# A transformer layer on one core: the first half's queries are fetched ahead of the second half's store

## The chip, the cores and the metric

The kernel runs on one core of a Trainium2 chip. The metric is the device time of one execution in microseconds (us); lower is better. A NeuronCore has five engines that run their own instruction streams and meet at semaphores: TensorE (PE, matrix products; PEld is its weight load), VectorE (DVE), ScalarE (ACT), GpSimd (POOL) and SyncE (SP). In this kernel SP issues every transfer; sixteen DMA engines carry them out.

## The reference

Input x is [4, 512, 256]: 4 batches of 512 tokens. One layer, in f32:

```python
x = x + _layernorm(attention(_layernorm(x), w_qkv, b_qkv, w_out, b_out))
x = x + _layernorm(ffn(_layernorm(x), W1, W2, W3))

# attention: 16 heads of 16, causal
qkv = x @ w_qkv.T + b_qkv
q = rope(q, pos); k = rope(k, pos)
attn = softmax(where(causal, -inf, q @ k.T * 16 ** -0.5))
out = (attn @ v) @ w_out.T + b_out

# ffn: 256 -> 1024 -> 256, with a Walsh-Hadamard transform of the hidden layer
hidden = fwht(silu(x @ W1.T) * (x @ W3.T))
out = hidden @ W2.T
```

## The kernel before, in words

The four batches follow one another, and each is a pipeline of stages. While batch b goes through the rest of its attention and its feed-forward, the queries and keys of batch b+1 are made and its first scores are computed. A product of f32 values is split into three products of a high and a low part (`triple`, L250), so each operand exists twice, as high and low.

**Queries and keys.** Four tiles of 128 tokens are multiplied with the weights (`qkv`), rotated by their position (rope; the sum of the two halves is `rotate`, L866) and transposed on PE (`turn_qk`, L383). ACT takes the high part of the transposed tile to `qk_s` (L597) and DVE the low part (L840). The score product needs queries and keys in another layout (heads stacked along the partitions, high and low beside each other), and that change of layout goes through scratch memory, `qk_scratch`. SP does it in `pack_qk`, in two halves of 256 tokens:

- `send(half)`, L274: two stores to scratch, 512 KB each, one waiting for the high and one for the low parts of that half;
- `fetch_k(half)`, L285: six fetches of keys, 128 KB each, after both stores of the half have landed;
- `fetch_q(half)`, L291: three fetches of queries, 256 KB each.

The order of these is a flag for each call, `EARLY_SEND`: its first entry is for batch 0, its second for batches 1 to 3.

```python
send(0)
fetch_k(0)
sp.wait_ge(S["v_done"], b * TILES + TILES)
if early_send:
    send(1)
    fetch_q(0)
else:
    fetch_q(0)
    send(1)
fetch_k(1)
fetch_q(1)
```

The wait for `v_done` (the last value product of the four tiles, L374) is there because the normed input `xt` lies in the same memory as `q_t`.

**Score units.** Before the exponentials, the maximum of every row of scores is found in units: four heads of the first query tile (128 keys each), two heads of the second (256 keys), one head of the third (384) and of the fourth (512). A unit is a few products on PE (`score_unit`, L411) and one masked maximum per head on DVE (L879). The first unit of a batch waits on `qk_in` for all nine fetches of the first half; the first unit with 384 keys waits on `qk_in_late` for the nine fetches of the second half. For batch 0 the units stand in the start of the program, for batches 1 to 3 among the feed-forward products of the batch before, in an order written out in `UNITS_AFTER`: first 36 products of W1 and W3, then a unit, then six products, and so on. PE takes its instructions in that order, so a unit that waits holds back every product behind it.

**Feed-forward.** For each of eight slices of the hidden layer: products with W1 and W3 (`up`), silu on ACT (L629), the product of the two on DVE (L957), high and low part on ACT (L635) and POOL (L762), and the product with W2 (`down`).

Of the kernel before, what the change touches and what calls it, by code (L numbers as in the profile page):

```python
# [133 lines left out]
FIRST_W2_PARTS = [14, 19]  # L134
ROOT_AFTER = 5

EARLY_SEND = (False, True)

NORMS = {"x": range(4), "y0": range(2), "y1": range(2, 4), "h0": range(2), "h1": range(2, 4),
         "z0": range(2), "z1": range(2, 4)}  # L140
# [3 lines left out]
def layer_kernel(nc, x, w_qkv, b_qkv, w_out, b_out, w1, w3, w2, rope, hadamard, eye, mask, selector, out):  # L144
    ctx = ExitStack()
    with ctx:
# [109 lines left out]
        def _(sp):  # L256
            def load_x(b):
                xv = x[bass.ds(b * TOKENS, TOKENS), :].rearrange("(t p) d -> p t d", p=P)
                sp.dma_start(xa[:, :, :], xv).then_inc(S["x_in"], 16)

            def load_xr(b):
                xv = x[bass.ds(b * TOKENS, TOKENS), :].rearrange("(t p) d -> p t d", p=P)
                sp.dma_start(xr, xv).then_inc(S["xr_in"], 16)
# [43 lines left out]
            def store(b):  # L307
                for half in range(2):
                    tiles = slice(2 * half, 2 * half + 2)
                    sp.wait_ge(S["final"], b * TILES + 2 * half + 2)  # L310
                    ov = out[bass.ds(b * TOKENS + half * (TOKENS // 2), TOKENS // 2), :].rearrange("(t p) d -> p t d", p=P)
                    sp.dma_start(ov, y[:, tiles, :]).then_inc(S["out_sent"], 16)
# [17 lines left out]
            sp.wait_ge(S["zeroed"], 2)  # L330
            pack_qk(0, EARLY_SEND[0])
            load_x(1)
            sp.wait_ge(S["split_l"], 4)
            load_xr(0)
            pack_qk(1, EARLY_SEND[1])
            for b in range(1, BATCHES - 1):
# [3 lines left out]
                load_xr(b)  # L340
                pack_qk(b + 1, EARLY_SEND[1])
            store(BATCHES - 2)
# [739 lines left out]
```

## Time and profile before

| | |
|---|---|
| median of 2 runs | 519.13 us (516.46 to 521.8) |
| the profiled execution | 519.06 us, of which the span is 517.3 us |
| PE busy | 420.7 us, 81% of the span |
| DVE, ACT, POOL busy | 282.1, 209.9 and 162.1 us |
| TensorE clock granted, mean | 0.913 of full speed |
| moved by DMA | 32.76 MB, mean 63 GB/s |

The span is the time from the first to the last instruction of the profiled execution; 1.8 us lie around it. Busy shares are means over stages that differ, so the table alone does not say what a wait in one stage costs. A clock of 1.00 is the upper of TensorE's two levels, 2.4 GHz, and 0.50 the lower, 1.2 GHz.

### The profile page before, as it was taken

The numbers are of one execution on the slowest core, as the hardware profiler recorded it, in microseconds if no ns is written. First come the engines' busy times: TensorE is split into PE (matmuls) and PEld (weight loads), VectorE is DVE, ScalarE is ACT, GpSimd is POOL, SyncE is SP. The second block draws the span as 40 slices with busy tenths as digits, with TensorE's granted clock in tenths as the row PEclk, the third lists the DMA queues.
The fourth block names the chain that finished last, engine by engine and source line by source line (L and its number), as shares of the span: only waits on it lengthen the run. The fifth ranks groups of instructions, "written<-read, shape, count | busy, mean of one in ns | idle before, by whom it ended". The sixth has DMA issues, their size and how long they took to land.

```text
span 517.3 us, 7874 instructions
## 1 busy us (share of the span) xinstructions
PE 420.7 (81%) x2880; PEld 349.0 (67%) x2880; DVE 282.1 (55%) x936; ACT 209.9 (41%) x302; POOL 162.1 (31%) x280
## 2 busy tenths in 40 slices
PE   1679687988669998988579988987679998957993
PEld 1569545557569976557579975566679875447992
DVE  7555594146716678246636686267436783173114
ACT  5444415843402317833312238823313239622222
POOL 4225002524402215624312127515122226412322
PEclk9989855999779999999789999999779999996996
DMA  8559700000792001100891002002960002000001
GB/s 234 192 137 196 157 1 0 3 1 0 155 234 61 1 1 42 42 0 1 188 226 37 1 1 81 1 1 75 208 124 1 3 0 82 2 1 1 1 0 42
DMA packets 31751, 32.76 MB, mean 63 GB/s; under 512 B 2400, under 2 KB 30816, under 8 KB 31712
## 3 DMA queue, kind: packets, MB, share of 16 engines
q1 hardware_dynamic: 31712, 32.25, 26.2%
q8 instruction: 23, 0.38, 0.3%
q14 instruction: 16, 0.13, 0.1%
HBM read 21.76 MB, written 10.49 MB: 62 GB/s over the span
## 4 chain that ended last, share of the span: by engine, by line
PE 56%; DVE 14%; DMA 10%; issue 8%; ACT 7%; SPq 3%; POOL 1%; DVEq 0%; ACTq 0%; POOLq 0%
PE ps L250 29%; PE ps L423 8%; PE ps L437 7%; DMA q_t<-qk_scratch 6%; PE ps L411 6%; ACT probs L623 5%; DVE masked_scores L879 3%; DMA qk_scratch<-qk_s 2%; SPq L291 2%; DMA raw_bias<-in_b_out 1%; PE ps L465 1%; DVE qk_s L840 1%; DVE xy L941 1%; DVE stats_h L826 1%; SPq L285 1%
## 5 line engine op out<-in xcount | busy, mean ns | idle before, releaser
L879 DVE CUSTOM_DVE_ANT_0 masked_scores<-ps,mask_row 128x128 bf16<-128x128 f32 (+3 forms) x256 | 114.4, 488 | 62.6 <-PE ps L411 61.7
L250 PE MATMUL ps<-xt,w_s 128*128 128x256 f32 x768 | 115.4, 301 | 0.0
L250 PEld LDWEIGHTS ps<-xt,w_s 128*128 128x128 f32 x768 | 110.1, 209 | 0.5
L411 PE MATMUL ps<-k_t,q_t 96*128 96x128 f32 (+3 forms) x256 | 77.4, 382 | 20.3 <-DMA q_t<-qk_scratch 14.7
L762 POOL TENSOR_TENSOR hid_s<-gate,hid_s 128x512 fp32r<-128x512 f32 x32 | 41.0, 1282 | 155.0 <-ACT hid_s L635 155.0
L623 ACT ACTIVATE probs<-ps 128x1280 f32<-128x1280 f32 x64 | 76.6, 1246 | 12.3 <-PE ps L423 10.9
L411 PEld LDWEIGHTS ps<-k_t,q_t 96*128 96x128 f32 x256 | 47.2, 215 | 34.4 <-DVE maxima L879 17.2
L423 PEld LDWEIGHTS ps<-q_t,k_t 128*128 128x128 f32 x256 | 45.7, 202 | 33.9 <-ACT probs L623 17.4
L423 PE MATMUL ps<-q_t,k_t 128*128 128x512 f32 (+3 forms) x256 | 58.0, 354 | 6.9 <-ACT probs L623 5.3
L250 PE MATMUL ps<-w_s,hid_s 128*128 128x256 f32 x384 | 60.0, 296 | 2.5 <-POOL hid_s L762 2.5
L629 ACT ACTIVATE gate<-ps 128x512 f32<-128x512 f32 x32 | 19.1, 596 | 100.2 <-PE ps L250 100.2
L250 PEld LDWEIGHTS ps<-w_s,hid_s 128*128 128x128 f32 x384 | 55.2, 202 | 3.8 <-POOL hid_s L762 2.9
L886 DVE COPY o_t<-ps 128x512 f32<-128x512 f32 x16 | 11.1, 691 | 72.6 <-PE ps L437 72.2
L957 DVE TENSOR_TENSOR gate<-gate,ps 128x512 f32<-128x512 f32 x32 | 21.9, 685 | 44.6 <-ACT gate L629 44.6
L778 POOL TENSOR_SCALAR_AFFINE_SELECT probs<-probs 128x384 f32<-128x384 f32 x64 | 34.7, 542 | 34.9 <-ACT probs L623 34.0
L437 PE MATMUL ps<-probs,v_t 128*32 128x128 f32 (+3 forms) x512 | 43.6, 441 | 0.9 <-POOL probs L781 0.9
L250 PE MATMUL ps<-wqkv_s,q_t 128*128 128x512 f32 (+1 forms) x192 | 41.3, 353 | 3.5 <-DVE bias_s L1014 3.5
L756 POOL TENSOR_TENSOR rot_s<-qk_b,rope_t 128x256 f32<-128x256 f32 x32 | 25.7, 823 | 49.0 <-ACT qk_b L613 41.1
L250 PEld LDWEIGHTS ps<-wqkv_s,q_t 128*128 128x128 f32 x192 | 31.9, 198 | 8.4 <-issue 3.9
L635 ACT ACTIVATE hid_s<-gate 128x512 fp32r<-128x512 f32 x32 | 20.2, 631 | 27.8 <-DVE gate L957 26.6
L597 ACT ACTIVATE xt<-ps 128x256 fp32r<-128x256 f32 x32 | 11.8, 383 | 44.7 <-PE ps L474 33.0
L383 PE MATMUL ps<-ident,rot 128*128 128x128 f32 x64 | 11.2, 301 | 21.7 <-DVE rot L866 21.7
(99 smaller groups left out, 480.1 us busy)
## 6 DMA issues: line engine op xcount, KB each, us to landing
qk_scratch<-qk_s SPq DMA_DIRECT2D x16, 512.0 KB, 4.7
k_t<-qk_scratch SPq DMA_DIRECT2D x48, 128.0 KB, 4.3
q_t<-qk_scratch SPq DMA_DIRECT2D x24, 256.0 KB, 7.1
xa<-in_x SPq DMA_DIRECT2D x4, 512.0 KB, 8.5
xy<-in_x SPq DMA_DIRECT2D x4, 512.0 KB, 3.6
out<-xy SPq DMA_DIRECT2D x8, 256.0 KB, 2.2
o_t<-in_w SPq DMA_DIRECT2D x1, 1024.0 KB, 10.0
raw_w<-in_w SPq DMA_DIRECT2D x1, 1024.0 KB, 8.6
```

Source lines behind the costliest of these rows:

```text
L250: ins = eng.matmul(o, lhs(i), rhs(j), start=first and n == 0, stop=last and n == 2, skip_group_check=skip)
L411: ins = pe.matmul(o[:, i * keys:(i + 1) * keys], q_t[0:QK_ROWS, h // 2, qt * P:qt * P + P], k_t[0:QK_ROWS, h, 0:keys], start=(i == 0), sto ...
L423: ins = pe.matmul(ps[:, col // 512, col % 512:col % 512 + n], k_t[:, h, kt * P:kt * P + P], q_t[:, h // 2, kt * P:TOKENS], start=(kt != 3) ...
L437: ins = pe.matmul(ps[32 * j:32 * j + 32, 6 + g % 2, kt * P:TOKENS], v_t[:, kt, h, :], probs[:, h % PROBS, KEY_COL[kt]:KEY_COL[kt] + TOKENS ...
L623: act.activation(probs[:, h % PROBS, :], src, ACT.Exp, scale=SCALE).then_inc(S["exp_done"], 1)
L629: act.activation(gate[:, a % 2, :], bank(2 * (a % 2)), ACT.Silu).then_inc(S["silu_done"], 1)
L635: act.activation(hid_s[:, a % 2, 0, :], gate[:, a % 2, :], ACT.Copy).then_inc(S["hid_h"], 1)
L756: ins = pool.tensor_tensor(o[:, :, e, :], src[:, :, 1 - e, :], tab[:, 1, e, :].unsqueeze(1).broadcast_to([P, 2 * HEADS, HALF]), ALU.mult)
L762: pool.tensor_tensor(hid_s[:, a % 2, 1, :], gate[:, a % 2, :], hid_s[:, a % 2, 0, :].bitcast(F32), ALU.subtract).then_inc(S["hid_l"], 1)
L778: pool.affine_select(out=v, in_=v, compare_op=ALU.is_ge, fill=0.0, base=0, pattern=[[0, 3], [1, P]], channel_multiplier=-1)
L879: ins = dve.tensor_tensor_reduce(masked_scores[:, SCORE_NO[n] % 2, i * keys:(i + 1) * keys], ps[:, banks[n], i * keys:(i + 1) * keys], mas ...
L957: dve.tensor_tensor(gate[:, n % 2, :], gate[:, n % 2, :], bank(2 * (n % 2) + 1), ALU.mult)\
```

## The change

The second entry of `EARLY_SEND` becomes False, so batches 1 to 3 take the order that batch 0 has already: the three fetches of the first half's queries are issued right behind the six of its keys, and the two stores of the second half after them.

```diff
-EARLY_SEND = (False, True)
+EARLY_SEND = (False, False)
```

On SP's queue this stands three times alike, once in each of batches 1, 2 and 3; the piece of batch 1, with what each row waits for (`qk_scratch` is the scratch memory, `k_t` and `q_t` the keys and queries as the scores read them):

```order
 L285 DMA k_t<-qk_scratch 16x8x256 [waits s_scratch_in]
 L285 DMA k_t<-qk_scratch 16x8x256 x5
-L274 DMA qk_scratch<-qk_s 128x4x256 [waits s_qk_h,s_v_done]
+L291 DMA q_t<-qk_scratch 32x8x256 [waits s_v_done]
+L291 DMA q_t<-qk_scratch 32x8x256 x2
+L274 DMA qk_scratch<-qk_s 128x4x256 [waits s_qk_h]
 L274 DMA qk_scratch<-qk_s 128x4x256 [waits s_qk_l]
-L291 DMA q_t<-qk_scratch 32x8x256 x3
 L285 DMA k_t<-qk_scratch 16x8x256 [waits s_scratch_in_late]
 L285 DMA k_t<-qk_scratch 16x8x256 x5
```

The three query fetches have moved ahead of the two stores, and the wait for `v_done` stands on the first of them instead of on the first store.

PE's queue is the same in both kernels. Its instructions at the place where it meets these transfers in batch 1 (`w_s` is a feed-forward weight, `hid_s` the hidden layer; the name `xt_65` is the normed input of the feed-forward):

```order
L250 MATMUL ps<-xt_65,w_s 128x256 [waits s_xt2_l]
L250 MATMUL ps<-xt_65,w_s 128x256 x23
L411 MATMUL ps<-k_t,q_t 128x128 [waits s_qk_l,s_qk_in]
L411 MATMUL ps<-k_t,q_t 128x128 x3
L250 MATMUL ps<-xt_65,w_s 128x256 x6
L411 MATMUL ps<-k_t,q_t 128x128 x4
L250 MATMUL ps<-xt_65,w_s 128x256 x6
```

Nothing moved here: the first score unit still stands behind the same feed-forward products, and the same products behind it.

And where PE meets the second half's fetches, also unchanged:

```order
L250 MATMUL ps<-w_s,hid_s 128x256 x11
L411 MATMUL ps<-k_t,q_t 128x384 [waits s_maxed,s_qk_in_late]
L250 MATMUL ps<-xt_65,w_s 128x256 [waits s_hidden]
L250 MATMUL ps<-xt_65,w_s 128x256 x5
L411 MATMUL ps<-k_t,q_t 128x384 [waits s_maxed]
```

The first unit with 384 keys is the one instruction group that waits for `qk_in_late`.

## Rows read from the trace of the kernel before

**Rows 1.** Who PE waited for, whole span: total us, times, longest

```profile
PE ps L411 <- DMA q_t<-qk_scratch: 14.7, 4, 4.3
```

**Rows 2.** The page's part 4, the chain's shares by line

```profile
PE ps L250 29%; PE ps L423 8%; PE ps L437 7%; DMA q_t<-qk_scratch 6%; PE ps L411 6%; ACT probs L623 5%; DVE masked_scores L879 3%; DMA qk_scratch<-qk_s 2%; SPq L291 2%; DMA raw_bias<-in_b_out 1%; PE ps L465 1%; DVE qk_s L840 1%; DVE xy L941 1%; DVE stats_h L826 1%; SPq L285 1%
```

**Rows 3.** The chain in order of time: start, us, what; batches 0 and 1

```profile
50.85 7.21 DMA q_t<-qk_scratch
...
142.18 8.71 DMA q_t<-qk_scratch
```

**Rows 4.** PE's timeline, batches 1 to 3: start, us, line, operands, [idle before it]

```profile
129.15 0.66 PE L383 MATMUL ps<-ident,rot 128*128 128x128 f32 x4 [1.58 <-DVE rot L866]
...
131.98 0.28 PE L374 MATMUL ps<-bias_s,sixty_fourth 128*128 128x256 f32 x1
...
150.93 1.11 PE L411 MATMUL ps<-k_t,q_t 96*128 96x128 f32 x4 [4.33 <-DMA q_t<-qk_scratch]
...
169.70 0.34 PE L411 MATMUL ps<-k_t,q_t 96*128 96x384 f32 x1
...
264.84 0.66 PE L411 MATMUL ps<-k_t,q_t 96*128 96x128 f32 x4 [3.02 <-DMA q_t<-qk_scratch]
...
377.72 0.67 PE L411 MATMUL ps<-k_t,q_t 96*128 96x128 f32 x4 [3.33 <-DMA q_t<-qk_scratch]
```

**Rows 5.** SP's timeline, issues of transfers: start, us for all, line, operands, count

```profile
33.55 2.71 SPq L285 DMA_DIRECT2D k_t<-qk_scratch  x6
36.30 2.58 SPq L291 DMA_DIRECT2D q_t<-qk_scratch  x3
38.92 1.00 SPq L274 DMA_DIRECT2D qk_scratch<-qk_s  x2
47.16 2.69 SPq L285 DMA_DIRECT2D k_t<-qk_scratch  x6
...
135.41 2.69 SPq L285 DMA_DIRECT2D k_t<-qk_scratch  x6
138.90 1.06 SPq L274 DMA_DIRECT2D qk_scratch<-qk_s  x2
...
250.75 2.69 SPq L285 DMA_DIRECT2D k_t<-qk_scratch  x6
...
261.24 2.67 SPq L285 DMA_DIRECT2D k_t<-qk_scratch  x6
263.95 1.42 SPq L291 DMA_DIRECT2D q_t<-qk_scratch  x3
...
362.93 2.69 SPq L285 DMA_DIRECT2D k_t<-qk_scratch  x6
```

**Rows 6.** Third query fetch: batch 0, issued 37.26; batch 2, late half (last: us to landing)

```profile
q_t<-qk_scratch SPq DMA_DIRECT2D x1, 256.0 KB, 7.3
q_t<-qk_scratch SPq DMA_DIRECT2D x1, 256.0 KB, 9.0
```

**Rows 7.** Stretches: length, PE, PEld, DVE, ACT, POOL busy, clock, DMA share, GB/s

```profile
136.40:142.00 5.60, 3.94 (x18) 3.52 (x19) 3.15 (x7) 2.21 (x6) 0.00 (x0) 0.54 1.09 157
142.00:145.00 3.00, 3.00 (x20) 3.00 (x20) 0.00 (x0) 0.00 (x0) 0.00 (x0) 0.72 1.09 370
145.00:148.00 3.00, 1.60 (x14) 1.40 (x12) 0.69 (x1) 1.23 (x2) 0.73 (x1) 1.00 1.04 214
```

**Rows 8.** The same view, for the clock: three stretches of units, and two others

```profile
150.93:169.70 18.77, 18.52 (x129) 18.32 (x130) 11.43 (x67) 4.55 (x9) 2.89 (x4) 0.83 0.44 85
264.84:282.21 17.37, 17.13 (x130) 16.93 (x131) 11.44 (x67) 4.55 (x9) 2.90 (x4) 0.90 0.54 102
377.72:396.66 18.94, 18.69 (x130) 18.49 (x130) 11.43 (x67) 4.55 (x9) 2.87 (x4) 0.82 0.30 58
...
58.00:62.00 4.00, 3.89 (x19) 3.89 (x20) 0.57 (x2) 0.00 (x0) 0.00 (x0) 0.57 0.64 200
126.00:130.00 4.00, 2.42 (x17) 2.05 (x16) 3.71 (x11) 1.14 (x3) 1.65 (x4) 1.00 0.00 0
```

## The prediction

> **What bounds the kernel now.** I read the chain of waits first: 29% of the span is the split products of L250, and a single transfer, the fetch of queries into `q_t`, holds another 6% [rows 2]. So TensorE is the bound in most stages, and what delays it there moves the end. The list of whom PE waited for names that fetch four times, 14.7 us in all [rows 1]. The chain in order of time shows the four places: the long piece ahead of a score unit, 7.21 us in batch 0 and 8.71 us in batch 1 [rows 3]. In PE's timeline three of the four waits are those of the first score unit of batches 1, 2 and 3: 4.33, 3.02 and 3.33 us [rows 4]. The fourth, the remaining 4.0 us, is batch 0's, and it is another wait: its third query fetch was issued at 50.85 [rows 3], behind the keys issued at 47.16 [rows 5], which makes it the late half. Batch 0 has the new order already and does not change.
>
> That the gain reaches the end is read from the stage behind the wait: from the first unit to the first unit with 384 keys PE is busy 18.52 of 18.77, 17.13 of 17.37 and 18.69 of 18.94 us [rows 8]. A wait taken away ahead of such a stretch moves all of it forward.
>
> **What the change removes: the store from ahead of the queries.** In batch 1 the DMA engines ran through SP's transfers in the order of issue, which the rates show: 157 GB/s while the keys (768 KB) came in, then 370 GB/s for about 3 us, which is the two stores (1 MB), then 214 GB/s for the queries [rows 7]. The queries stood behind about 2.8 us of stores (1.05 MB at 370 GB/s).
>
> How early they will land now I take from batch 0, where the trace shows the new order itself. There the first keys were issued at 33.55, and the third query fetch, issued at 37.26, landed 7.3 us later, at 44.6 [rows 5, 6]: 11.0 us after the first keys. In batches 1 to 3 the same distance, from the first keys' issue to the start of the first unit, is 150.93 - 135.41 = 15.5, 264.84 - 250.75 = 14.1 and 377.72 - 362.93 = 14.8 us [rows 4, 5]. PE was ready for the unit at 146.60, 261.82 and 374.39 (start less idle time). With 11.0 us the queries are there at 146.4, 261.75 and 373.9: ahead of PE each time, so all of 4.33 + 3.02 + 3.33 = 10.7 us goes. Bounds: the slowest landing that I find for such a block of nine fetches is the late half of batch 2, whose third query fetch, the last of the three issued from 263.95 to 265.37, began near 264.9 and took 9.0 us, that is to 273.9, or 12.7 us after its first keys at 261.24 [rows 5, 6]; but those were issued while other queries were still on their way, as the first half's will not be. With 12.7 us a wait of 1.5, 1.6 and 1.2 us would be left, 4.3 in all. Taking only the 2.8 us of stores off would leave 1.5, 0.2 and 0.5, 2.2 in all. I take none left, by batch 0, the only row with this order; the bound is 6.4 to 10.7 us of gain.
>
> **What goes with the wait: half the clock.** After each of the three waits PE runs for some microseconds at the lower of its two levels. Over the stretches from the first unit to the first with 384 keys the granted clock is 0.83, 0.90 and 0.82 [rows 8]. These stretches hold the same work, and 18.77 x 0.17 + 17.37 x 0.10 + 18.94 x 0.18 = 3.2 + 1.7 + 3.4 = 8.3 us is what full clock would give back; take the 3.2, 1.7 and 3.4 off and all three come to 15.5 to 15.6 us. Batch 0 shows the same after its wait of 4.0 us: 0.57 over the next four microseconds [rows 8]. A short wait does not do it: with 1.58 us idle ahead of a transpose the clock stayed at 1.00 [rows 4, 8]. So without the wait, or with the 1.5 us that the bounds leave, I expect full clock and 8.3 us. Bounds: nothing, if the clock falls in that place for a reason other than this idle time, to 3 x 3.4 = 10.2 us, if the executions that make up the median mostly fall for as long as in batches 1 and 3. I take 8.3.
>
> Why the price differs between three like waits (1.7 against 3.4 us) the rows do not say. The Trainium skill (TensorE: Matmul & The Clock Gate, Part 1) says that the monitor of PE's activity is free-running, its phase unrelated to the kernel's. By that rule the term is a draw in each execution, between 3 x 1.7 = 5.1 and 3 x 3.4 = 10.2 us by the rows above, where the one profile gives 8.3; the differing clocks of the three stretches agree with it.
>
> **What the change adds and moves.** Nothing is added: the same eleven transfers per half. The wait for `v_done` now stands on the first query fetch. The value product it stands for starts at 131.98 and takes 0.28 us, and the keys ahead of it in the queue are issued until 138.1 [rows 4, 5], so this wait costs nothing; in batch 1 SP is even free 0.8 us before the store could go (138.90). What is moved back is the late half. The stores now follow the queries' issue (2.58 us for three in batch 0), and the second keys wait for the stores to land. In batch 0, in this order, the second keys were issued 47.16 - 33.55 = 13.6 us after the first, and the late queries landed at 50.85 + 7.21 = 58.06, 24.5 us after them [rows 3, 5]. Put onto 135.41, 250.75 and 362.93 that is 159.9, 275.3 and 387.4. The unit that needs them stands 15.6 us behind the first unit at full clock, so at 146.60 + 15.6 = 162.2, 277.4 and 390.0 if the whole gain is had. That leaves 2.1 to 2.6 us in hand: hidden, but the next thing to come late. If the late block takes 12.7 us instead of batch 0's 58.06 - 47.16 = 10.9, 0.3 to 0.8 us are left. Behind the late half stands only the load of x for the batch after, which comes about 2 us later (before, the keys of the late half were issued at 146.86, and 13.6 us after 135.41 is 149.0); its first reader is in the next iteration, past the end of this feed-forward, so I cost it at nothing.
>
> **The sum.** The profiled execution took 519.06 us, almost the median of the two runs shown (519.13), so no correction is due. 519.06 - 10.7 - 8.3 = 500.1 us.
>
> **Rivals.** *The wait goes, the clock falls all the same.* From 136.4 to 145 PE already runs largely at the lower level (0.54 and 0.72 [rows 7]) and the clock comes back just ahead of the units; it might go down again in their lighter work. For it: nothing but that closeness. Against it: batch 2's stretch recovered in the midst of the units. Then 519.06 - 10.7 = 508.4, or 512.7 with the wait's upper bound left.
>
> *The queries do not come earlier.* If the sixteen engines run unevenly, the landing is set by the slowest of them and not by what stands ahead: between the end of the bytes and the unit's start there were more microseconds in batch 1 (15.5) than in batch 2 (14.1). Then the waits stay as they are, and the time with them: about 517 to 519. Against it stands batch 0 with its 11.0. The Trainium skill (DMA: Bandwidth & Descriptors, Queues, rings and completion order) states the rule behind this rival: data descriptors carry no barrier, and completion is not first in, first out for an issuing engine. By that rule alone the place in the queue would promise nothing; batch 0's 11.0 us against 14.1 to 15.5 speaks against it here.
>
> *The wait moves to the late half, and the kernel gets slower.* The unit with 384 keys would then stand where the first unit stood. The price of a wait of w us there is w, and up to 3.4 us of clock, as the wait of 4.0 us in batch 0 shows. A stage gains (10.7 + 8.3) / 3 = 6.3 us, so it loses as soon as w + 3.4 is over 6.3, w over 2.9: the late queries would have to land 2.3 + 2.9 = 5.2 us after the 159.9 that I work out, that is after 165. With w = 6.5, landing at 168.7 in batch 1, each stage would lose 3.6 us: 530 us. For it: the stores' landing, the keys and the queries now stand one behind the other with no slack inside. Against it: batch 0 ran the same chain in 24.5 us.
>
> **How the numbers follow.** A measurement of this kernel can tell about 2%, 10.4 us, from no change; 2% faster is 508.7. Chances: the forecast, 500 us, 0.56; its own range is 496 to 507: 4.3 us more for the wait's bound, 2.5 less for stretches that all fell by 3.4, and the 2.7 us to either side by which the two runs of before lie from their median. The clock falls all the same, 508 to 513, 0.18. The queries come no earlier, or the late half eats most of the gain, 513 to 521, 0.18. Slower, around 530, 0.08. The range, 496 to 515, holds the first two cases and a part of the third. Faster by over 2%: the forecast and half of the second, 0.65; slower 0.08; the rest, 0.27, within.
>
> **What would show it.** In the new profile PE's waits for `q_t` would be batch 0's 4.0 us alone, or that and rests of up to 1.6 us; SP's timeline would have the query fetches right behind the keys at +2.7 us; the first unit would follow the first keys after 11.2 to 11.5 us, where PE itself is ready; the clock over the stretches of units would be near 1.00 and each of them near 15.6 us. A wait of PE at the first unit with 384 keys in batches 1 to 3 would show that the late half has no slack. I am wrong if the first unit still starts over 13 us behind the first keys, or if that new wait is over 2 us.

## The result, and the profile after

| | before | changed |
|---|---|---|
| median | 518.35 us, 10 runs (515.94 to 523.88) | 501.54 us, 11 runs (500.83 to 503.20) |
| the profiled execution | 519.06 us, span 517.3 | 502.13 us, span 500.4 |
| clock granted, mean | 0.913 | 0.923 |

The ratio is 0.9679, with a 95% interval of 0.9654 to 0.9704: 3.2% faster. Forecast was 500.1 us, with a range of 496 to 515.

Whom PE waited for, after, and the chain's shares by line from part 4 of the page:

```profile
PE ps L411 <- DMA q_t<-qk_scratch: 5.3, 3, 4.6
...
PE ps L250 29%; PE ps L423 8%; PE ps L437 7%; DMA qk_scratch<-qk_s 6%; PE ps L411 5%; ACT probs L623 5%; DMA q_t<-qk_scratch 5%; DVE masked_scores L879 3%; SPq L285 2%; DMA raw_bias<-in_b_out 2%; PE ps L465 2%; SPq L291 1%; DVE xy L941 1%; DVE stats_h L826 1%; DVE maxima L879 1%
```

Of 14.7 us of waiting for the queries [rows 1], 5.3 are left, and 4.6 of them are one wait, batch 0's. In the chain, the store to scratch, 2% before [rows 2], now holds 6%: the path through the late half has moved up. PE's timeline shows each place (start, us, line, operands, idle before it): the first row is batch 0, then first unit and first unit with 384 keys of batches 1, 2 and 3.

```profile
58.70 0.69 PE L411 MATMUL ps<-k_t,q_t 96*128 96x384 f32 x1 [4.57 <-DMA q_t<-qk_scratch]
...
146.68 0.66 PE L411 MATMUL ps<-k_t,q_t 96*128 96x128 f32 x4
...
162.92 0.44 PE L411 MATMUL ps<-k_t,q_t 96*128 96x384 f32 x1 [0.23 <-DMA q_t<-qk_scratch]
...
255.57 0.66 PE L411 MATMUL ps<-k_t,q_t 96*128 96x128 f32 x4 [0.46 <-DMA q_t<-qk_scratch]
...
271.42 0.34 PE L411 MATMUL ps<-k_t,q_t 96*128 96x384 f32 x1
...
363.97 0.56 PE L411 MATMUL ps<-k_t,q_t 96*128 96x128 f32 x4
...
379.70 0.34 PE L411 MATMUL ps<-k_t,q_t 96*128 96x384 f32 x1
```

Where 4.33, 3.02 and 3.33 us stood ahead of the first units [rows 4], there are now 0, 0.46 and 0; a wait of 0.23 us is new, at the late half of batch 1. That is 10.7 - 0.7 = 10.0 us less. The stretches from first unit to first unit with 384 keys, in the view of rows 8 (clock, DMA share and GB/s at the end):

```profile
146.68:162.92 16.24, 15.77 (x130) 15.36 (x129) 11.40 (x68) 5.40 (x11) 4.26 (x5) 1.00 0.87 175
255.57:271.42 15.85, 15.61 (x129) 15.40 (x130) 11.25 (x67) 4.67 (x10) 4.18 (x5) 1.00 0.90 180
363.97:379.70 15.73, 15.49 (x131) 15.29 (x130) 11.33 (x68) 5.18 (x10) 4.17 (x5) 1.00 0.70 127
```

The clock is 1.00 in all three, and they take 47.6 us (the new wait of 0.23 left out) instead of 55.1 [rows 8]: 7.5 us less. Batch 0's wait is 0.6 us longer than in the profile of before (4.57 against 4.0). 10.0 + 7.5 - 0.6 = 16.9 us, which is the difference of the two profiled executions, 519.06 - 502.13; the stretches in between differ by 0.5 us at most, to either side, and cancel.

SP's timeline shows the new order, and what became of the late half:

```profile
135.69 2.69 SPq L285 DMA_DIRECT2D k_t<-qk_scratch  x6
138.42 1.42 SPq L291 DMA_DIRECT2D q_t<-qk_scratch  x3
139.88 1.00 SPq L274 DMA_DIRECT2D qk_scratch<-qk_s  x2
150.58 2.69 SPq L285 DMA_DIRECT2D k_t<-qk_scratch  x6
```

The queries are issued right behind the keys; the second keys, which in batch 2 of before were issued 10.5 us after the first (250.75 and 261.24 [rows 5]), now follow 14.9 us after them in batch 1 and 14.4 in batches 2 and 3. The DMA rates of the same place, and the store's piece of the chain there (start, us, what):

```profile
143.00:146.00 3.00, 3.00 (x24) 3.00 (x24) 0.00 (x0) 0.60 (x1) 0.00 (x0) 0.88 1.13 220
146.00:148.70 2.70, 2.70 (x24) 2.59 (x23) 1.78 (x10) 0.63 (x1) 1.27 (x1) 1.00 1.03 350
148.70:151.30 2.60, 2.60 (x24) 2.60 (x24) 2.37 (x18) 0.63 (x2) 0.02 (x1) 1.00 0.05 18
...
149.00:150.00 1.00, 1.00 (x11) 1.00 (x10) 0.77 (x9) 0.60 (x1) 0.00 (x0) 1.00 0.08 28
150.00:151.00 1.00, 1.00 (x11) 1.00 (x10) 1.00 (x8) 0.00 (x0) 0.00 (x0) 1.00 0.01 4
151.00:152.00 1.00, 1.00 (x10) 1.00 (x10) 1.00 (x10) 0.63 (x1) 0.02 (x1) 1.00 0.34 95
```

```profile
140.38 10.19 DMA qk_scratch<-qk_s
```

The queries (220 GB/s) now run ahead of the stores (350 GB/s). Behind the stores the sixteen engines do almost nothing for 2.6 us (share 0.05), but the stores are not over at 148.70: from 149 on the share of 0.08 is little more than one engine of sixteen (0.06), which goes on with its part until about 150.2. The stores land at 150.57 (140.38 + 10.19), and the second keys are issued at once, at 150.58; their first bytes move at about 151.5. So about 1.3 us pass without bytes, and ahead of them about 1 us with one engine at work. The landing records of the trace say the same: fifteen engines had landed their part by 149.51, the last at 150.57. Before, the queries' transfer filled this time.

The Trainium skill (DMA: Bandwidth & Descriptors, Anatomy of one DMA — SWDGE (gpsimd) path) puts about 2.0 us of fixed cost on a transfer of that path, most of it the receipt of the last write, heaviest for HBM. For these stores, which SP issues, the trace shows less: about 0.4 us from the last bytes at about 150.2 to the landing at 150.57. Most of the 1.9 us between 148.70, where the other engines are done or nearly so, and the second keys' issue (150.58) is the one late engine.

### The profile page after: what moved, and what is told of

It reads as the page before. It is cut to its first block, busy times and chain, and to the rows that moved or that the text cites. A ratio compares the mean times of both kernels' runs of the same rounds, so it can differ in the third digit from the quotient of the medians.

```text
span 500.4 us, 7871 instructions
## 1 busy us (share of the span) xinstructions
PE 413.8 (83%) x2880; PEld 342.2 (68%) x2880; DVE 281.5 (56%) x936; ACT 210.0 (42%) x302; POOL 162.1 (32%) x280
## 3 DMA queue, kind: packets, MB, share of 16 engines
q1 hardware_dynamic: 31712, 32.25, 28.1%
## 4 chain that ended last, share of the span: by engine, by line
PE 55%; DVE 12%; DMA 12%; issue 7%; ACT 7%; SPq 4%; POOL 1%; DVEq 0%; ACTq 0%; POOLq 0%
PE ps L250 29%; PE ps L423 8%; PE ps L437 7%; DMA qk_scratch<-qk_s 6%; PE ps L411 5%; ACT probs L623 5%; DMA q_t<-qk_scratch 5%; DVE masked_scores L879 3%; SPq L285 2%; DMA raw_bias<-in_b_out 2%; PE ps L465 2%; SPq L291 1%; DVE xy L941 1%; DVE stats_h L826 1%; DVE maxima L879 1%
## 5 line engine op out<-in xcount | busy, mean ns | idle before, releaser
L250 PE MATMUL ps<-xt,w_s 128*128 128x256 f32 x768 | 112.5, 296 | 0.0
L250 PEld LDWEIGHTS ps<-xt,w_s 128*128 128x128 f32 x768 | 107.3, 204 | 0.5
L411 PE MATMUL ps<-k_t,q_t 96*128 96x128 f32 (+3 forms) x256 | 74.8, 369 | 10.8 <-DMA q_t<-qk_scratch 5.3
L623 ACT ACTIVATE probs<-ps 128x1280 f32<-128x1280 f32 x64 | 76.6, 1247 | 12.2 <-PE ps L423 11.1
L411 PEld LDWEIGHTS ps<-k_t,q_t 96*128 96x128 f32 x256 | 44.2, 200 | 24.8 <-DVE maxima L879 17.1
L250 PE MATMUL ps<-w_s,hid_s 128*128 128x256 f32 x384 | 57.5, 287 | 2.5 <-POOL hid_s L762 2.5
L250 PEld LDWEIGHTS ps<-w_s,hid_s 128*128 128x128 f32 x384 | 52.8, 193 | 3.8 <-POOL hid_s L762 2.9
L886 DVE COPY o_t<-ps 128x512 f32<-128x512 f32 x16 | 11.1, 691 | 72.4 <-PE ps L437 72.0
## 6 DMA issues: line engine op xcount, KB each, us to landing
o_t<-in_w SPq DMA_DIRECT2D x1, 1024.0 KB, 10.2
```

What stands on the lines that cost most here:

```text
L250: ins = eng.matmul(o, lhs(i), rhs(j), start=first and n == 0, stop=last and n == 2, skip_group_check=skip)
L411: ins = pe.matmul(o[:, i * keys:(i + 1) * keys], q_t[0:QK_ROWS, h // 2, qt * P:qt * P + P], k_t[0:QK_ROWS, h, 0:keys], start=(i == 0), sto ...
L623: act.activation(probs[:, h % PROBS, :], src, ACT.Exp, scale=SCALE).then_inc(S["exp_done"], 1)
```

## The experiments

Times are compared as ratios to the kernel before on the same chip, since the chips differ a little: its median was 521.74 us beside the first four below, 521.42 beside the next three and 518.56 beside the last two.

**One batch alone.** The flag becomes a list of four, with the new order in batches 0 and 1.

```diff
-EARLY_SEND = (False, True)
+EARLY_SEND = (False, False, True, True)
...
-                pack_qk(b + 1, EARLY_SEND[1])
+                pack_qk(b + 1, EARLY_SEND[b + 1])
```

> The new order in batch 1 alone; batches 2 and 3 keep the old one. My theory is that each batch gains by itself what its own trace rows show: in batch 1 the wait ahead of the first unit (4.33 us before, now 0.2 in front of a later unit) and the clock of the stretch behind it (18.77 us before, 16.0 now), 4.1 + 2.8 = 6.9 us, so about 511.5 us, ratio 0.987, with waits for q_t of 3 to 3.4 us left in batches 2 and 3. Rival: the gain is not local but comes of how the whole run falls against the clock; then the time is anywhere between 502 and 518 and the two remaining waits say nothing about it.

Measured: 515.66 us, ratio 0.9876 (0.9815 to 0.9938), where 0.987 was expected. PE's timeline, and the stretches, of batch 1 in the new order and of batches 2 and 3, which kept the old one:

```profile
148.79 0.66 PE L411 MATMUL ps<-k_t,q_t 96*128 96x128 f32 x4
...
259.23 0.66 PE L411 MATMUL ps<-k_t,q_t 96*128 96x128 f32 x4 [1.64 <-DMA q_t<-qk_scratch]
...
371.50 0.67 PE L411 MATMUL ps<-k_t,q_t 96*128 96x128 f32 x4 [4.25 <-DMA q_t<-qk_scratch]
```

```profile
148.79:164.63 15.84, 15.60 (x129) 15.40 (x130) 11.26 (x67) 5.09 (x10) 4.17 (x5) 1.00 0.91 171
259.23:275.06 15.83, 15.59 (x129) 15.39 (x130) 11.25 (x67) 4.56 (x9) 3.17 (x5) 1.00 0.55 112
371.50:388.88 17.38, 17.14 (x129) 16.94 (x130) 11.25 (x67) 4.55 (x9) 2.90 (x4) 0.90 0.45 66
```

Batch 1 has no wait ahead of its first unit and full clock behind it, while batches 2 and 3 still wait: the gain is a batch's own. The time alone would not show it, as it also lies in the rival's 502 to 518. The waits left were 1.6 and 4.3 us and not 3 to 3.4: the same order gives waits that differ by this much from batch to batch. Half of the difference is one late engine: in batch 3 fifteen engines had landed the queries by 370.00, the last at 371.45; in batch 2 the last was 0.1 us behind. Behind the short one the clock held at 1.00, behind the long one it fell.

**Half of the store ahead.** The high parts' store goes ahead of the queries, the low parts' stays behind; `send` gets the parts as an argument.

```diff
-                else:
+                elif b == 0:
                     fetch_q(0)
                     send(1)
+                else:
+                    send(1, ((0, "qk_h"),))
+                    fetch_q(0)
+                    send(1, ((1, "qk_l"),))
```

> One of the two stores of the second half (512 KB, the high parts) goes ahead of the queries again in batches 1 to 3, the other stays behind them. My theory, bytes ahead in the queue: the queries land half of the store's 2.8 us later than in the changed kernel, some 12.4 to 13 us after the first keys; the first units wait about 1.2, 1.9 and 0.6 us, too short for the clock to fall, and the time is 503.5 to 505.5, ratio 0.972 to 0.975. Rival, the slowest DMA engine and not the place in the queue sets the landing: the units start 14 us or more behind the first keys and the time is 515 or more. Second rival, any wait here brings the clock down: 508 or more.

Measured: 507.69 us, ratio 0.9735 (0.9682 to 0.9787), inside the first theory's 0.972 to 0.975. The first units of this kernel (the line has moved):

```profile
152.48 0.66 PE L415 MATMUL ps<-k_t,q_t 96*128 96x128 f32 x4 [1.96 <-DMA q_t<-qk_scratch]
...
261.49 0.66 PE L415 MATMUL ps<-k_t,q_t 96*128 96x128 f32 x4 [1.13 <-DMA q_t<-qk_scratch]
...
370.86 0.66 PE L415 MATMUL ps<-k_t,q_t 96*128 96x128 f32 x4 [1.49 <-DMA q_t<-qk_scratch]
```

```profile
152.48:168.32 15.84, 15.60 (x130) 15.40 (x131) 11.26 (x67) 4.55 (x9) 2.89 (x4) 1.00 0.79 135
```

With their first keys issued at 139.09, 249.38 and 358.09 the units start 13.4, 12.1 and 12.8 us behind them, between the 11.0 to 11.8 of the changed kernel and the 14.1 to 15.5 of before [rows 4, 5]. Half the bytes ahead, about half the delay: what stands ahead in the queue sets the landing, to within the spread of 1.3 us between batches. And waits of 1.1 to 2.0 us did not bring the clock down: all three stretches took 15.84 or 15.85 us at 1.00 (batch 1's is shown).

**TensorE kept busy through the wait.** The old order, with extra products ahead of the first unit; they write to a PSUM bank that is free there.

```diff
                 if n == 0:
+                    if b:
+                        pe.wait_ge(S["qk_l"], b * TILES + TILES)
+                        for i in range(24):
+                            pe.matmul(ps[:, 7, 0:256], w1_s[:, 0, i % CH, 0:P], xt2[:, 0, i % CH, 0:256],
+                                      start=True, stop=True, skip_group_check=True)
                     pe.wait_ge(S["qk_in"], (b + 1) * 144)
```

> The old order, with 24 extra products into a PSUM bank that is free there, put ahead of the first unit of batches 1 to 3, so that TensorE works through most of the wait for the queries; they change no result. The queries land as before (14 to 15.5 us after the first keys), so nothing of the wait itself is won. My theory, that the idle time brings the clock down and costs 7 to 8 us by it: the clock stays at 1.00 behind the wait, the three stretches of units take 15.7 to 16 us, and the time is 510.5 to 512, ratio 0.985 to 0.988. Rival, the clock falls there for another reason (the lighter work of the units): the stretches stay at 17 to 19 us and the time is 518 or a little over.

Measured: 515.99 us, ratio 0.9895 (0.9839 to 0.9952); expected were 0.985 to 0.988, a little more gain than came, and by the rival no gain. The extra products and the first units of batches 1 and 2, then the three stretches:

```profile
148.43 3.04 PE L394 MATMUL ps<-xt,w_s 128*128 128x256 f32 x24
153.76 0.66 PE L416 MATMUL ps<-k_t,q_t 96*128 96x128 f32 x4 [2.29 <-DMA q_t<-qk_scratch]
...
267.72 0.66 PE L416 MATMUL ps<-k_t,q_t 96*128 96x128 f32 x4 [1.11 <-DMA q_t<-qk_scratch]
```

```profile
153.76:171.16 17.40, 17.15 (x130) 16.95 (x130) 11.43 (x67) 4.55 (x9) 2.90 (x4) 0.90 0.51 92
267.72:283.56 15.84, 15.60 (x130) 15.40 (x130) 11.26 (x67) 4.55 (x9) 2.90 (x4) 1.00 0.49 99
378.98:394.71 15.73, 15.49 (x131) 15.29 (x130) 11.25 (x67) 4.55 (x9) 2.89 (x4) 1.00 0.44 74
```

The queries come no earlier in batches 1 and 2 (the units start 16.3 and 15.5 us behind the first keys, issued at 137.47 and 252.22); in batch 3 the unit follows the extra products without a wait, 14.7 us behind the keys (364.30). All the same, 24 products that compute nothing of use make the kernel 1% faster, because the clock holds. In batches 2 and 3 the stretches are as short as in the changed kernel; in batch 1, where the filling was too short and 2.29 us of idle time were left, the clock fell all the same (0.90). So it is the idle time that brings the clock down here, not the lighter work of the units, and the fall has a price of its own: the stretches are 55.1 - 49.0 = 6.1 us shorter, and the time is 5.5 us less (1.05% of 521.74), with an interval of some 2.5 to 8.4.

**The late half put back by a load.** In batches 1 and 2 the load of x for the next batch goes between the late store's landing and the second keys.

```diff
                     sp.wait_ge(S["scratch_in" if half == 0 else "scratch_in_late"], b * 32 + 32)
+                    if half and 0 < b < BATCHES - 1:
+                        load_x(b + 1)
...
-                load_x(b + 1)
                 store(b - 1)
```

> The changed kernel, with the load of x for the next batch (512 KB) issued between the landing of the late store and the second half's keys, in batches 1 and 2; it puts the late half back by about 0.5 us of issue and 1.4 to 1.9 us of transfer. If the late half has the 2.1 to 2.3 us in hand that the prediction worked out, no unit waits for it and the time stays at 501.5, ratio 0.968. If the hand is what the trace of the changed kernel shows (none in batch 1, some 1.8 us in batch 2), the first unit with 384 keys waits about 2 us in batch 1 and 0 to 0.6 in batch 2, and the time is 503.5 to 504.5, ratio 0.971 to 0.974.

Measured: 503.50 us, ratio 0.9647 (0.9599 to 0.9695), no slower than the changed kernel. This missed, and tells the two apart badly:

```profile
153.03 0.37 SPq L259 DMA_DIRECT2D xa<-in_x  x1
153.45 2.88 SPq L287 DMA_DIRECT2D k_t<-qk_scratch  x6
```

```profile
152.50:154.00 1.50, 1.50 (x15) 1.50 (x15) 1.50 (x10) 0.20 (x1) 0.00 (x0) 1.00 0.01 2
```

The second keys are issued only 0.4 us later for the load. Batch 1's late half was there 28.1 us after its first keys (137.64, unit at 165.75 after a wait of 0.27), against 27.2 in the changed kernel, and its first unit too had started 0.9 us later in the same count. From the second keys' issue to the unit it is 12.3 us in both kernels (165.75 - 153.45 and 162.92 - 150.58). The load did not run in the pause: the pause is there in this kernel too, and the bytes start behind it, at 154. Why 512 KB more ahead of the keys cost so little stays open; the late engine's lag is one thing that hides it, as it was 1.0 us for the late queries of the changed kernel (161.86 to 162.88) and 0.2 us here (165.47 to 165.70).

**The changed kernel again, and the late half put back by two stores.** In batches 1 to 3 the second half of `qk_s` is stored once more, to a memory that nothing reads (1 MB), ahead of the second keys. The diff is cut: the declaration of that memory and its semaphore, and a wait for it at the end of the program, are left out.

```diff
                     sp.wait_ge(S["scratch_in" if half == 0 else "scratch_in_late"], b * 32 + 32)
+                    if half and b:
+                        for s in range(2):
+                            sp.dma_start(spare_words[s, :, c].rearrange("(c p) t -> p c t", p=P),
+                                         qk_s[:, s, :, c].bitcast(F32)).then_inc(S["spare_out"], 16)
```

> The changed kernel once more, so that the two beside it are compared with it on one chip. Ratio to before as measured already, 0.968, between 0.962 and 0.970; first units wait at most 0.5 us in batches 1 to 3, the clock behind them is 1.00, and the first unit with 384 keys waits in batch 0 (4.5 us or more) and hardly in batch 1 (up to 0.5 us).

> The changed kernel with two extra stores (1 MB in all, to a memory of their own that nothing reads) issued in batches 1 to 3 between the landing of the late store and the second half's keys; they put the late half back by about 2.8 us, twice what the load of x could. If 2.1 to 2.6 us were in hand, as the prediction has it, the units with 384 keys wait 0.2 to 0.7 us in each batch, and the time is 502 to 504, ratio 0.968 to 0.972. If next to nothing is in hand in batch 1 and 1 to 2 us in batches 2 and 3, as the trace of the changed kernel suggests, the waits are near 2.8, 1.3 and 0.5 us, with a fall of the clock behind the first of them, and the time is 505.5 to 509, ratio 0.974 to 0.980: the wait that was removed begins to come back at the late half.

Measured: the changed kernel 502.79 us, ratio 0.9639 (0.9596 to 0.9682); with the two stores 513.38 us, 0.9843 (0.9797 to 0.9890), above even the later of the two ranges. The first units with 384 keys of the latter, and the clock behind them in batches 1, 2 and 3:

```profile
167.48 0.45 PE L417 MATMUL ps<-k_t,q_t 96*128 96x384 f32 x1 [2.82 <-DMA q_t<-qk_scratch]
...
278.50 0.44 PE L417 MATMUL ps<-k_t,q_t 96*128 96x384 f32 x1 [1.19 <-DMA q_t<-qk_scratch]
...
389.55 0.44 PE L417 MATMUL ps<-k_t,q_t 96*128 96x384 f32 x1 [2.79 <-DMA q_t<-qk_scratch]
```

```profile
167.40:176.00 8.60, 8.52 (x55) 8.52 (x56) 3.52 (x11) 2.30 (x4) 0.69 (x1) 0.80 0.01 3
...
278.40:287.00 8.60, 8.50 (x68) 8.49 (x69) 4.48 (x14) 2.30 (x4) 2.19 (x2) 1.00 0.10 32
...
389.50:398.00 8.50, 8.45 (x55) 8.44 (x56) 3.52 (x11) 2.30 (x4) 0.64 (x1) 0.80 0.00 1
```

Waits of 2.8, 1.2 and 2.8 us, and two falls of the clock worth 8.6 x 0.20 and 8.5 x 0.20, 1.7 us each: 6.8 + 3.4 = 10.2 us of the 10.6 by which it is slower. In batch 1 the late half lands 30.4 us behind the first keys (167.48 - 137.09) against 27.7 in the changed kernel beside it, 2.7 later. What was in hand can be read in that changed kernel itself, from the third fetch of the late queries in batches 2 and 3 (issued at 263.93 and 373.21; last: us to landing) and the units that need them:

```profile
q_t<-qk_scratch SPq DMA_DIRECT2D x1, 256.0 KB, 7.9
q_t<-qk_scratch SPq DMA_DIRECT2D x1, 256.0 KB, 8.1
...
273.58 0.34 PE L411 MATMUL ps<-k_t,q_t 96*128 96x384 f32 x1
...
381.56 0.34 PE L411 MATMUL ps<-k_t,q_t 96*128 96x384 f32 x1
```

They landed at 271.8 and 381.3: 1.7 and 0.3 us in hand, and none in batch 1 (a wait of 0.18), not 2.1 to 2.6.

**Batch 0 the other way.** Batch 0 waits at its late half, so there the old order is tried.

```diff
-EARLY_SEND = (False, False)
+EARLY_SEND = (True, False)
```

> The changed kernel with batch 0 turned the other way: there the late store goes ahead of the first half's queries, since batch 0 waits for its late half and not for its first. By the same reasons the queries of batch 0 land about 14 to 15.5 us after the first keys instead of 11, and its first unit waits 1.5 to 3 us; the second keys are issued after 10.3 to 11.5 us instead of 14.3, and the late half lands 2 to 4 us earlier, so its wait of 4.6 us or more falls to under 2. Net gain of 0.5 to 3 us against the changed kernel, ratio to before 0.962 to 0.967. Rival: the two waits only change places, or the first one also holds up the transform of W2 that stands behind it, and the time is that of the changed kernel or up to 2 us more.

> The version with batch 0 in the old order and batches 1 to 3 in the new one, a second time. If its lead over the changed kernel (498.56 against 502.79 us in the first measurement, with runs that overlapped) is real, the ratio to before is 0.955 to 0.963 and 2 to 5 us under the changed kernel beside it; if it was luck of the clock in the start of the program, the two are within 1.5 us.

> The changed kernel beside it, on the same chip: ratio 0.962 to 0.970.

Measured: 498.56 us, ratio 0.9573 (0.9526 to 0.9619), against 502.79 beside it; the second time 500.63, 0.9644 (0.9590 to 0.9697), against 502.06, 0.9674 (0.9629 to 0.9718). Batch 0's first unit and first unit with 384 keys, and the stretch between, from the first measurement (the first wait's releaser is not named; it ends as the queries come):

```profile
48.34 4.07 PE L411 MATMUL ps<-k_t,q_t 96*128 96x128 f32 x18 [1.84 <-issue]
...
59.58 0.41 PE L411 MATMUL ps<-k_t,q_t 96*128 96x384 f32 x1 [0.24 <-DVE maxima L879]
```

```profile
48.34:59.58 11.24, 10.99 (x65) 10.82 (x66) 7.26 (x53) 3.19 (x4) 0.22 (x1) 0.70 1.04 202
```

As expected the wait at the late half is gone (4.6 to 6.9 us in the profiles of the changed kernel) and one of 1.8 us stands at the first unit; the clock fell in that stretch, to 0.70, and takes part of it back. The execution shown took 502.30 us, the longest of its six. The medians lie 4.2 and 1.4 us under those of the changed kernel, but the runs (496.41 to 503.43) overlap with those of the changed kernel beside it (500.97 to 504.29), and so do the intervals. By the sign set beforehand, the second difference, within 1.5 us, counts as luck of the clock. Whether this version is faster stays open.

## Why the prediction was right, and where it was off

**The store ahead of the queries, right.** The first units start 11.0, 11.5 and 11.8 us behind the first keys (146.68 - 135.69, 255.57 - 244.10, 363.97 - 352.16), as batch 0's 11.0 had it; in batches 1 and 3 that is when PE itself was ready. 10.0 us of the 10.7 were won. The half store shows that the bytes ahead are the cause. The rival by which the landing does not depend on the place in the queue has fallen, but its premise was not empty: in the trace of before the last engine landed the queries 1.25 us behind the other fifteen in batches 1 and 3 (149.64 to 150.89, 376.43 to 377.68), and 0.08 in batch 2. So 2.6 us of the 10.7 are this lag and not the stores' bytes; in the changed kernel it is 0.04 at most. Why it went with the stores is not shown. The Trainium skill (DMA: Bandwidth & Descriptors, Queues, rings and completion order) says that completion is not first in, first out for an issuing engine. The trace agrees in so far as one engine came in late; for whole blocks of 0.75 to 1 MB the place in the queue decided all the same.

**The clock, right in kind, 0.8 us too high.** 7.5 us came back instead of 8.3. The stretches at full clock take 15.7 to 16.0 us, not 15.5 to 15.6: taking off the whole length times the missing clock takes off too much. The idle gaps in a stretch, which no clock shortens, are only 0.25 us (18.77 - 18.52) and explain 0.04 us of each stretch; the rest stays open. The filler kernel shows that the idle time brings the clock down, and the rival by which it falls in the lighter work of the units has fallen with it. The stretches from first unit to first unit with 384 keys that fell lost either about 1.7 us or about 3.3 (0.90 or 0.82 and 0.83). The Trainium skill (TensorE: Matmul & The Clock Gate, Part 1) says that the monitor of PE's activity is free-running; that like waits were followed by losses of two sizes agrees with it. The executions of before are also spread wider (515.94 to 523.88) than those of the changed kernel (500.83 to 503.20), as they would be if each had several such draws and the latter fewer; waits of different length would spread them too, and the runs do not separate the two.

**The late half's hand, wrong in size.** The term "2.1 to 2.6 us in hand" was 0 in batch 1 (a wait of 0.23). In batches 2 and 3 the third fetch of the late queries, issued at 262.20 and 370.22, landed as follows:

```profile
q_t<-qk_scratch SPq DMA_DIRECT2D x1, 256.0 KB, 7.5
q_t<-qk_scratch SPq DMA_DIRECT2D x1, 256.0 KB, 7.1
```

At 269.7 and 377.3, that is, with the units at 271.42 and 379.70: about 1.7 and 2.4 us in hand, where the second measurement of the same kernel had 1.7 and 0.3. I took the term from the one execution of batch 0 that the profile held: 13.6 us to the second keys and 10.9 from them to the late queries. The changed kernel's batches 1 to 3 took 14.4 to 14.9 (batch 0 itself 14.3 there), and 12.3, 11.1 and 10.8; in batch 1 the upper row for the late block that I gave, 12.7, was the nearer one. What the term had no place for is the one late engine: in batch 1 it put back the stores by 1.06 us (149.51 to 150.57) and the late queries by 1.02 (161.86 to 162.88), together the whole hand. It cost only those 0.23 us, but the next transfer that is put ahead of the late half costs most of its length, as the two extra stores did: there the rival "the wait moves to the late half" became real, at the price of the wait and 1.7 us of clock behind two of the three.

**The load of x**, costed at nothing, cost nothing that the chain shows.

**Small slips in the sums**, without weight for the forecast: the stretches less their missing clock come to 15.5 to 15.7 us; the range took 2.5 us for stretches that all fall by 3.4, where its own bound gives 10.2 - 8.3 = 1.9; and PE's own readiness lies 11.1 to 11.5 us behind the first keys (261.82 - 250.75), not 11.2.

## What to carry to other kernels

In a queue whose transfers run in the order of issue, put what is waited for first ahead of what is waited for later, and read from the rates in the trace how many microseconds stand ahead. Then work out what is late next, over several stages or executions: a hand of two microseconds taken from a single one was there in some batches and gone in others, since one late engine of sixteen can use it up. A wait of TensorE has a second price in the work behind it, when the clock falls; it is read from the granted clock of the stretch that follows, and can be had back even without ending the wait, by giving TensorE something to do.

## What the runs showed of the hardware that was not expected

- In batches 1 to 3 waits of 1.13, 1.49, 1.64 and 1.96 us left the clock at 1.00, and those of 2.29, 2.8 and 4.25 us and the three of before were followed by a fall. In batch 0 of the last version a wait of 1.84 us was followed by one too (0.70), so the length of the wait alone does not decide; what else counts these runs do not separate.
- With the old order the same wait varied from 1.64 to 4.25 us between two batches of one program.
- One engine of sixteen landed up to 1.3 us behind the others with stores and up to 1.45 us with fetches, in some batches and not in others of the same program. Which engine it is, and why, these runs do not show.
- A store that is fetched again left the DMA engines without bytes for 1.0 to 1.4 us between its last bytes and the first bytes of the fetch (batches 1 to 3 of the changed kernel), and in batches 1 and 3 with one engine at work for about 1 us ahead of that. In the kernel before, another transfer stood between.
